# RWKV stage of a vision tower: transposes and differences by channel block, the short tile's transposes in the token banks, two of eight key relus on VectorE

**Profiler page.** The page is one execution under the profiler, slowest core; times in us unless marked ns, Lnnn a source line. Parts: engine busy times, 40 slices in busy tenths (PEclk is TensorE's granted clock), DMA queues, the critical chain, the costliest instruction groups (busy, mean ns, idle before and its releaser), DMA issues. The chain is left out here.

```text
span 1865.4 us, 26210 instructions
## 1 busy us (share of the span) xinstructions
PE 1432.6 (77%) x9168; PEld 1102.4 (59%) x9168; DVE 1314.6 (70%) x2439; ACT 682.4 (37%) x1341; POOL 552.0 (30%) x603
## 2 busy tenths in 40 slices
PE   6713889988899889999899876777777637999910
PEld 5512667766677667767677664555555426777710
DVE  4878899988989988899798834565656443545434
ACT  0012553455434553345534431322222214655500
POOL 1830123322233222332232213425354330000065
PEclk9856999999999989999999987988888858999965
DMA  5410000000000010000100003000000022342223
GB/s 183 152 63 11 13 1 18 7 30 24 1 18 7 16 37 1 1 24 7 34 1 1 1 1 147 1 1 20 8 20 6 27 71 100 124 146 76 84 65 100
DMA packets 31663, 76.73 MB, mean 41 GB/s; under 512 B 6328, under 2 KB 19000, under 8 KB 27832
## 3 DMA queue, kind: packets, MB, share of 16 engines
q1 hardware_dynamic: 27960, 65.77, 10.0%
q0 software_dynamic: 3584, 9.44, 1.7%
HBM read 58.68 MB, written 16.52 MB: 40 GB/s over the span
## 5 line engine op out<-in xcount | busy, mean ns | idle before, releaser
L744 PE MATMUL rw_ps_tok<-rw_Wcv,rw_kf 128*128 128x256 f32 (+1 forms) x1536 | 255.2, 345 | 0.0
L768 PE MATMUL rw_ps_mat<-rw_xk,rw_Wcks 128*128 128x288 f16 x1536 | 213.8, 300 | 49.7 <-ACT rw_relu L892 28.2
L744 PEld LDWEIGHTS rw_ps_tok<-rw_Wcv,rw_kf 128*128 128x128 f32 (+1 forms) x1536 | 220.9, 172 | 34.0 <-issue 8.3
L768 PEld LDWEIGHTS rw_ps_mat<-rw_xk,rw_Wcks 128*128 128x128 f16 x1536 | 151.9, 102 | 109.3 <-ACT rw_relu L892 37.4
L709 PE MATMUL rw_ps_mat<-rw_xa,rw_Wa 128*128 128x288 f32 x768 | 202.2, 422 | 4.6 <-DVE rw_xa L1051 4.6
L642 POOL TENSOR_SCALAR rw_tr<-rw_tr 128x512 f32<-128x512 f32 (+1 forms) x48 | 74.1, 1555 | 431.4 <-ACT rw_tr L904 431.1
L709 PEld LDWEIGHTS rw_ps_mat<-rw_xa,rw_Wa 128*128 128x128 f32 x768 | 148.3, 196 | 48.3 <-issue 7.3
L1132 DVE RECIPROCAL rw_BB<-rw_PP 128x1152 f32<-128x1152 f32 x16 | 117.5, 7342 | 0.0
L912 ACT ACTIVATE rw_kv<-rw_ps_tok 128x256 f32<-128x256 f32 (+1 forms) x96 | 33.3, 346 | 221.6 <-PE rw_ps_tok L744 221.4
L2231 PE MATMUL ep_ps_y<-ep_W2s,ep_hids 128*128 128x256 f16 (+1 forms) x960 | 108.3, 273 | 6.8 <-ACT ep_hids L2271 4.5
L744 PE MATMUL rw_ps_tok<-rw_Wo,rw_ys 128*128 128x256 f32 (+1 forms) x384 | 80.2, 374 | 42.5 <-DVE rw_ys L1139 28.9
(11 more groups left out here) (209 smaller groups left out, 2785.8 us busy)
## 6 DMA issues: line engine op xcount, KB each, us to landing
ep_W<-in_W SPq DMA_DIRECT2D x16, 1024.0 KB, 6.6
tok_pT<-in_patchesT SPq DMA_DIRECT2D x4, 1728.0 KB, 11.6
tok_pR<-in_patches SPq DMA_DIRECT2D x4, 1536.0 KB, 15.5
exp_in<-at_zeros SPq DMA_DIRECT2D x4, 1152.0 KB, 8.2
rw_Wck<-in_Wck SPq DMA_DIRECT2D x16, 256.0 KB, 2.6
rw_Wcv<-in_Wcv SPq DMA_DIRECT2D x4, 1024.0 KB, 5.6
ep_xr<-exp_in SPq DMA_DIRECT2D x8, 512.0 KB, 4.0
exp_out<-ep_y SPq DMA_DIRECT2D x8, 512.0 KB, 3.1
```

The costliest lines, as they stand in the source:

```text
L744: a = nc.tensor.matmul(ps_tok[rows, bank, 0:of.stop - of.start], x[:, m, first:first + r], w[:, m, of], start=(m == 0), stop=(m == depth - 1))
L768: a = nc.tensor.matmul(ps_mat[:, 2 * (m % 2) + h, 0:HALF], Wcks[:, w, b * FF + m * P:b * FF + (m + 1) * P], xk[:, x, b, h * HALF:(h + 1) * ...
```

**Old kernel.**

| what | value |
|---|---|
| time, median of 3 runs (lowest, highest) | 1871.28 us (1869.26, 1874.52) |
| the profiled execution: its time / its span | 1867.24 us / 1865.4 us |
| TensorE busy (matmul) | 1432.6 us, 77% |
| VectorE busy | 1314.6 us, 70% |
| ScalarE busy | 682.4 us, 37% |
| GpSimd busy | 552.0 us, 30% |
| VectorE busy from 300 to 1000 us of the span | 626.13 of 700 us |
| TensorE busy from 300 to 1000 us of the span | 628.42 of 700 us |

**Reference program.**

```python
for l in range(L):
    h = layernorm(x, ln1_w[l], ln1_b[l])
    hh = time_shift(h)
    xk = h * tmk[l] + hh * (1 - tmk[l])        # xv and xr likewise
    k = jnp.einsum('btc,oc->bto', xk, Wk[l])   # v likewise
    sr = jax.nn.sigmoid(jnp.einsum('btc,oc->bto', xr, Wr[l]))
    rwkv = sr * wkv(time_decay[l], time_first[l], k, v)   # a scan over the tokens
    x = x + jnp.einsum('bto,co->btc', rwkv, Wo[l])
    h = layernorm(x, ln2_w[l], ln2_b[l])
    hh = time_shift(h)
    xk = h * cmk[l] + hh * (1 - cmk[l])
    xr = h * cmr[l] + hh * (1 - cmr[l])
    kf = jnp.square(jax.nn.relu(jnp.einsum('btc,fc->btf', xk, Wck[l])))
    kv = jnp.einsum('btf,cf->btc', kf, Wcv[l])
    x = x + jax.nn.sigmoid(jnp.einsum('btc,oc->bto', xr, Wcr[l])) * kv
```

**Change tried.** The transposes of a norm now run over channel block 0 of the four full tiles (into one ps_t bank), then channel block 1 (into the other), then both blocks of the short tile, which go to columns 256 to 383 of a token bank (ps_tok). ScalarE writes h by channel block, 512 columns and then 64 columns. VectorE takes dh one block at a time (an instruction of 575 columns and a copy of 16, in place of 1150 and 32) and mixes the block right after it where it can. ScalarE copies the first mix to f16 (xk) between its two last evictions of the key stage instead of within the transposes of chunk s+2. The relus of key blocks 1 and 4 go to VectorE, which writes them to kf, between its instructions of the scan of chunk s+1; ScalarE squares them in place, in the order 0, 2, 3, 1, 5, 6, 4, 7.

```diff
@@ -376,6 +376,11 @@
     PIECES = 4
     PIECE = NB * FF // PIECES
     PASSES = ((0, 0), (0, 1), (1, 0))
+    CK_DVE = (1, 4)
+    CK_ACT = tuple(m for m in range(FB) if m not in CK_DVE)
+    SQUARES = (0, 2, 3, 1, 5, 6, 4, 7)
+    MAIN = 4 * P
+    REST = CT - MAIN
     with ExitStack() as ctx:
         def sb(name, shape, dt=F32):
             return ctx.enter_context(nc.sbuf_tensor("rw_" + name, shape, dt))
...
@@ -664,43 +670,37 @@
                 credit(pe, t1_ready, t2_ready, a_ready, wo_ready, ck_ready, cr_ready, cv_ready)
                 wait = lambda m, s, j=None: pe.wait_ge(m.sem, m.at(s, j))
 
-                def transposes(xn, made_, ready, bank, free, s):
-
-                    for q, tiles in enumerate(GROUPS):
-                        wait(made_, s, tiles[-1] + 1)
-                        free(q)
-                        if TILES[tiles[0]][1] < P:
-                            pe.sem_inc(carrier, 1)
-                        dst = ps_t[:, bank(q), :]
-                        width = sum(TILES[i][1] for i in tiles)
-                        for i in tiles:
-                            r = TILES[i][1]
-                            at = TILES[i][0] - TILES[tiles[0]][0]
-                            for b in range(NB):
-                                a = nc.tensor.transpose(dst[:, b * width + at:b * width + at + r],
-                                                        xn[0:r, i, b * P:(b + 1) * P], ident[0:r, 0:r])
+                def transposes(xn, made_, ready, rest, free, s):
+
+                    for b in range(NB):
+                        free(b)
+                        for i in range(NT - 1):
+                            if b == 0:
+                                wait(made_, s, i + 1)
+                            a = nc.tensor.transpose(ps_t[:, b, i * P:(i + 1) * P], xn[:, i, b * P:(b + 1) * P], ident[:])
                         a.then_inc(ready.sem, 1)
+                    wait(made_, s)
+                    pe.sem_inc(carrier, 1)
+                    for b in range(NB):
+                        a = nc.tensor.transpose(ps_tok[:, rest, D + b * REST:D + (b + 1) * REST],
+                                                xn[0:REST, NT - 1, b * P:(b + 1) * P], ident[0:REST, 0:REST])
+                    a.then_inc(ready.sem, 1)
 
                 def t1(s, first=False):
-                    def free(q):
-                        if first:
-                            if s[1] == 1 or q == 2:
-                                wait(t1_out, (0, s[1] - 1) if q < 2 else s, 6 if q < 2 else 2)
-                        elif q < 2:
-                            wait(t2_out, later(s, -2), 2 * q + 4)
+                    def free(b):
+                        if not first:
+                            wait(t2_out, later(s, -2), 2 * b + 1)
+                        elif s[1] == 1:
+                            wait(t1_out, (0, 0))
+                    transposes(xn1, xn1_made, t1_ready, 1, free, s)
+
+                def t2(s):
+                    def free(b):
+                        if has(s, 1):
+                            wait(t1_out, later(s, 1), 2 * b + 1)
                         else:
-                            wait(t1_out, s, 2)
-                    transposes(xn1, xn1_made, t1_ready, lambda q: (q + 1) % 2, free, s)
-
-                def t2(s):
-                    def free(q):
-                        if q == 2:
-                            wait(t2_out, s, 2)
-                        elif has(s, 1):
-                            wait(t1_out, later(s, 1), 2 * q + 4)
-                        else:
-                            wait(t2_out, later(s, -1), 6 - 2 * q)
-                    transposes(xn2, xn2_made, t2_ready, lambda q: q % 2, free, s)
+                            wait(t2_out, later(s, -1), 2 * b + 1)
+                    transposes(xn2, xn2_made, t2_ready, 0, free, s)
 
                 def channel_major(dst_pair, w, x):
 
@@ -709,6 +709,13 @@
                             a = nc.tensor.matmul(ps_mat[:, 2 * dst_pair + h, 0:HALF], w(b),
                                                  x(b)[:, h * HALF:(h + 1) * HALF], start=(b == 0), stop=(b == NB - 1))
                     return a
+
+                def evicted(s, m):
+
+                    if m in CK_DVE:
+                        wait(ck_dve, s, CK_DVE.index(m) + 1)
+                    else:
+                        wait(ck_relu, s, CK_ACT.index(m) + 1)
 
                 def keys(s, js, after_ck):
 
...
@@ -755,11 +762,11 @@
                     wait(xk_high, s)
                     for m in range(FB):
                         if m >= 2:
-                            wait(ck_relu, s, m - 1)
+                            evicted(s, m - 2)
                         elif has(s, 1):
                             wait(a_out, later(s, 1), 5 + m)
                         else:
-                            wait(ck_relu, later(s, -1), FB - 1 + m)
+                            evicted(later(s, -1), FB - 2 + m)
                         for h in range(2):
                             for k, (x, w) in enumerate(PASSES):
                                 if m == h == 0 and k == 2:
@@ -773,13 +780,14 @@
 
                 def channel_gate(s):
                     wait(mixb, s, 4)
+                    if has(s, 2):
+                        wait(t1_out, later(s, 2))
                     for i, (first, r) in enumerate(TILES):
                         free_tok(s, 1, i)
                         product(s, 1, i, xr, Wcr, NB).then_inc(cr_ready.sem, 1)
 
                 def channel_values(s):
-                    for odd in range(2):
-                        wait(ck_sq[odd], s)
+                    wait(ck_sq, s)
                     for i, (first, r) in enumerate(TILES):
                         free_tok(s, 2, i)
                         product(s, 2, i, kf, Wcv, FB).then_inc(cv_ready.sem, 1)
...
@@ -829,33 +837,30 @@
                     src = pk[:, layer:layer + 1, k:k + 2, :] if isinstance(layer, int) else pk[:, bass.ds(layer, 1), k:k + 2, :]
                     nc.scalar.activation(dst[:], src, ACT.Copy).then_inc(done, 1)
 
-                def evict(ready, h, par, par_copied, out_, bank, s, layer, between=lambda: None):
+                def evict(ready, h, par, par_copied, out_, rest, s, layer):
 
                     act.wait_ge(par_copied, layer + 1)
-                    for q, tiles in enumerate(GROUPS):
-                        width = sum(TILES[i][1] for i in tiles)
-                        first = TILES[tiles[0]][0]
-                        wait(ready, s, q + 1)
-                        for b in range(NB):
-                            nc.scalar.activation(h[:, b, first:first + width], ps_t[:, bank(q), b * width:(b + 1) * width],
-                                                 ACT.Identity, bias=par[:, 0, 1, b:b + 1], scale=par[:, 0, 0, b:b + 1]
-                                                 ).then_inc(out_.sem, 1)
-                        if q == 0:
-                            between()
-
-                def t1(s, between=lambda: None):
+                    for b in range(NB):
+                        bias, scale = par[:, 0, 1, b:b + 1], par[:, 0, 0, b:b + 1]
+                        wait(ready, s, b + 1)
+                        nc.scalar.activation(h[:, b, 0:MAIN], ps_t[:, b, :], ACT.Identity, bias=bias, scale=scale
+                                             ).then_inc(out_.sem, 1)
+                        wait(ready, s)
+                        nc.scalar.activation(h[:, b, MAIN:CT], ps_tok[:, rest, D + b * REST:D + (b + 1) * REST], ACT.Identity,
+                                             bias=bias, scale=scale).then_inc(out_.sem, 1)
+
+                def t1(s):
                     if s[1] % CHUNKS == 0:
                         layer = s[0] + s[1] // CHUNKS
                         copy_pack(pks_1, layer, LN1W, pk1_copied)
                     wait(mixa, later(s, -1))
-                    evict(t1_ready, h1, pks_1, pk1_copied, t1_out, lambda q: (q + 1) % 2, s, s[0] + s[1] // CHUNKS,
-                          between)
+                    evict(t1_ready, h1, pks_1, pk1_copied, t1_out, 1, s, s[0] + s[1] // CHUNKS)
 
                 def t2(s):
                     if s[1] == 0:
                         copy_pack(pks_2, s[0], LN2W, pk2_copied)
                     wait(mixb, later(s, -1))
-                    evict(t2_ready, h2, pks_2, pk2_copied, t2_out, lambda q: q % 2, s, s[0])
+                    evict(t2_ready, h2, pks_2, pk2_copied, t2_out, 0, s, s[0])
 
                 def images(ap):
                     return ap.rearrange("p h (n t) -> p h n t", t=T)
@@ -886,15 +891,23 @@
                 def channel_keys(s, ms):
 
                     for m in ms:
+                        if m in CK_DVE:
+                            wait(ck_dve, s, CK_DVE.index(m) + 1)
+                            nc.scalar.activation(kf[:, m, :], kf[:, m, :], ACT.Square).then_inc(ck_sq.sem, 1)
+                            continue
```

(105 more changed lines are left out.)

**Outcome.** Run time went up by 1.7%.

The changed kernel takes 1902.61 us (median of 4 runs, 1898.31 to 1903.89) against 1870.37 us before: 1.0166 times the time of before, with a 95% interval of 1.0145 to 1.0186, so about 32 us slower. The profiled execution has a span of 1902.1 us (1865.4 before). From the first to the last step's product ys (start to start, 15 step lengths) VectorE needs 919.7 us, before 882.0; behind the start of the last one 803.9 us are left (804.2 before). The loss is all in the RWKV steps, 2.5 us in each.

The account below looks back on a forecast made before the run. VectorE was taken to set the pace: 1.9 us added against 2.1 saved, plus a likeliest 0.4 us wait, net +0.2 us a step, times 16 about +3 us. Forecast 1874 us, between 1852 and 1887.

Parts of the forecast that it names:

- the pace setter: Around the change VectorE sets the pace, in one step of about 57 us.
- two waits to be saved: VectorE's waits for h (2.18 us a step) and the f16 key-input copy (0.51 us): 2.1 us expected saved.
- VectorE's wait for h: Before the differences: 2.18 us a step, about 1.6 us less with two evictions needed instead of six.
- The wait for the f16 copy: VectorE's 0.5 us wait should vanish, as the copy no longer queues behind the next chunk's transposes.
- The two split difference stages: On VectorE, half-width differences of 0.75 us or so with small copies: each stage grows about 0.3 us, 0.6 in all.
- the two relus at 1.3: Two relus of 576 columns at some 0.65 us each add 1.3 us a step to VectorE.
- VectorE's wait for key block 4: VectorE may stand waiting for this block in the channel keys: 0 to 0.8 us a step, likeliest 0.4.
- the chain: ScalarE takes block 0's exponentials before block 2's relu; TensorE waits for that relu, VectorE perhaps for key block 4.
- that chain: VectorE's pace-setting work with its waits for h and the f16 copy, 45.9 and 11.4 us over the stage.
- TensorE's stalls in the keys: In the channel keys, 0.77 us for a relu in one place, said mostly not to count.
- The prediction's way to a faster kernel: Relus hide in VectorE's waits and both waits go: 57.3 us less against about 30 us added, ending near 1848 us.

**Why the prediction was wrong.**

The main cause of the loss is that the two relus on VectorE, and above all the place of the second, hold up the engine that sets the pace. With both relus back on ScalarE the kernel took 1842.55 us; with them on VectorE but the second one 3.5 us later in its order 1865.29 us; as changed 1902.61 us. Of the 60 us between the first and the last, some 23 are the relus' own busy time (22.7 us in 15 steps) and some 37 come from VectorE standing idle in front of the second relu and from what this lateness sets off; 28 of these 37 us went too when only ScalarE's order was changed, so that TensorE had the key block ready in time.

- The engine was named half rightly. The prediction had VectorE as the pace setter and two waits to be saved; without the relus the new order of transposes and differences with the earlier f16 copy does gain 1.5% (1842.55 us). But TensorE was as near to setting the pace, as told below, and 31.3 us of its own waits in the transposes went with the same order.
- VectorE's wait for h, the normalised and transposed tokens, was to shrink by 1.6 us a step and shrank by 1.1 (42.4 to 26.1 us over 15 steps). The part that was mis-sized is what two evictions by ScalarE take: 512 columns took 0.77 us and 64 columns 0.41 us, together 1.07 us, where the prediction left 0.6 of 2.18 us. The Trainium skill (ScalarE: Activation LUTs, section "What ACT_TABLE_LOAD costs", on the ACTIVATE instruction) gives 186 ns, 0.833 ns for each element and some 93 ns for each per-partition scale or bias; with both, an estimate from that is 0.80 and 0.43 us, and the trace agrees. A short eviction is nearly all fixed part.
- The wait for the f16 copy was to vanish, 0.5 us a step; it did, and it was worth 0.76 us (11.4 us over 15 steps).
- The two split difference stages were put at 0.6 us a step and cost 0.71; the two relus at 1.3 and cost 1.51 (0.758 us each). These terms were nearly right.
- The first step that failed is the size of VectorE's wait for key block 4, the input of its second relu: "0 to 0.8 us, likeliest 0.4". It was 0.86 us in every step, just outside the range and twice the likeliest value, and with two waits of 1.78 us for the first relu's input the idle time before the relus was 1.1 us a step (16.9 us over 15). The prediction had found the chain, with ScalarE's exponentials ahead of the relu of block 2, but had let it end at VectorE. It closes there: the exponentials wait for VectorE's scan, the relu of block 2 for them, TensorE for that relu, VectorE for TensorE. With the relu and square of block 2 ahead of the exponentials, and nothing else edited, the idle time before the relus was 3.6 us and the kernel took 1874.67 us.
- The second and larger step that failed is that the wait was to cost only itself. The 13 us that VectorE stood before the second relu were worth 37 us when that relu was moved. The prediction treated TensorE as a follower with time to spare, whose stalls "lie beside that chain". Before the change TensorE had none: it began the output product right behind ys, the last values that VectorE makes in a step (592.83 and 593.17 us in the step shown), and in 8 of 15 steps 1.6 to 3.3 us later still. Once VectorE was late, TensorE stood 3.5 to 5.0 us in front of the output product in all of the 14 steps between the first and the last. Its granted clock over that product, read where the 24 matmuls lie together, was then 0.58 to 0.75 instead of the 1.00 of most steps before, and VectorE in turn waited for the product. The idle time before the residual was 26.4 us in the changed kernel and 11.5 us with the second relu moved. With TensorE kept busy by unused matmuls in that gap the output product was back at 1.00 in 12 of 14 steps and took 4.45 us instead of 6.00, and the kernel 1890.02 us. The Trainium skill (TensorE: Matmul & The Clock Gate, Part 1) says that the engine falls back to 1.2 GHz when it idles; the rows agree in the main, with 0.63 granted behind an idle time of 5.03 us and 1.00 behind one of 0.67. The same idle time does not always have the same effect: behind 3.54 us the product was at 0.72 in the changed kernel and took 6.00 us, but at 1.00 and 4.45 us in two steps of the kernel of before with only the relus added.
- TensorE's stalls in the keys "mostly do not count", the prediction said, and that held in a stronger way than meant: with the second relu moved, TensorE lost 30.6 us waiting for it and the kernel was 37 us faster. A stall in the keys costs little here; one in front of the output product, which VectorE needs next, costs much.
- One term was put at nothing and explains part of the distance between before and after, but none of the distance between the variants: VectorE's other instructions were busy 11.8 us longer (790.3 to 802.1 us), and equally so with the relus on ScalarE (802.2). Before, the mixes behind ys were stretched (90.0 us for 88), after it are ys itself (21.3 to 31.9 us) and the scan, while the mixes took 77.9. They overlap GpSimd's gate and residual. That it is this overlap was read from the timelines; no run took GpSimd's work away.
- With every term as measured the sum comes out. In us a step: the wait for h -1.09, the f16 copy -0.76, the split differences +0.71, the relus +1.51, the idle time before them +1.13, the one before the residual +0.30 and the other instructions +0.79 make +2.59, against 2.51 measured and +0.2 predicted. The prediction's way to a faster kernel has a slip beside that: 1871 less 57.3 and plus 30 is 1844, not 1848 us.

What stays open: the kernel with the unused matmuls lost some 8 us at its end, 3.2 us of them in the last RWKV step and 4.7 us in the attention and expert stages, where it does nothing different, and the record does not show why. Nor does it show how the 6.3 us before the differences divide, what of the 37 us is the lower clock and what the idle time itself, or what one relu alone on VectorE would cost, since no run had only one.

**What to carry to other kernels.**

Work moved to the engine that sets the pace cost here about its busy time (some 23 us), and its place in that engine's order cost more (37 us): put it where its input is sure to be there, even if another engine with slack then waits for it. Follow each new wait once round the engines before sizing it, and where two engines end a step together, treat each as critical: here an extra microsecond on VectorE turned into idle time on TensorE, and mostly into a lower clock too.

**What the runs showed of the hardware.**

The last instruction of a step on VectorE, ys, has two f32 inputs of 1152 columns in SBUF. It took 1.36 us where it started ahead of GpSimd's addition and 2.30 us where it started behind one. Timeline of the changed kernel, ys behind an addition:

```profile
488.09 2.25 POOL L658 TENSOR_TENSOR X<-X,rw_kv 128x512 f32<-128x512 f32 x1
...
489.26 2.30 DVE L1166 TENSOR_TENSOR rw_ys<-rw_K,rw_BB 128x1152 f32<-128x1152 f32 x1
490.31 1.83 POOL L656 TENSOR_TENSOR rw_kv<-rw_tr,rw_kv 64x256 f32<-64x256 f32 x1
```

GpSimd's addition, 1.27 us elsewhere, ends at 490.34, and ys ends 1.22 us later. In the kernel before the order is the other one:

```profile
591.47 1.36 DVE L1139 TENSOR_TENSOR rw_ys<-rw_K,rw_BB 128x1152 f32<-128x1152 f32 x1
591.91 2.06 POOL L650 TENSOR_TENSOR rw_kv<-rw_tr,rw_kv 128x512 f32<-128x512 f32 x1 [4.29 <-ACT rw_kv L912]
```

Here it is the addition that takes longer. The Trainium skill (SBUF — State Buffer, "SBUF: two separate sides") says that a VectorE instruction with two SBUF inputs and a GpSimd instruction that reads SBUF share a pair of ports, which the one that starts first holds to its end while the other blocks; both rows look like it. Which of VectorE's instructions pays is then a matter of phase. In the changed kernel the pair of additions begins 2.5 us ahead of ys in most steps, where before it began 0.1 to 0.4 us behind it in the larger part of them; with that, some 12 us went from the mixes, and ys and the scan took longer.
